# Layer 1 attention: scores and reciprocals of ready pairs issued between the projections, keys scaled by ScalarE

**Profiler page.** One profiled execution on the slowest core, in us unless ns is written; L12 is line 12 of the kernel. 1 busy time (PEld: TensorE's weight loads), 2 busy tenths in 40 slices (PEclk: granted clock), 3 DMA queues, 4 the chain that ended last, 5 costly groups with the idle time before them and its releaser, 6 DMA issues. The chain is left out here.

```text
span 1017.5 us, 18962 instructions
## 1 busy us (share of the span) xinstructions
PE 853.1 (84%) x6148; PEld 725.8 (71%) x6149; DVE 682.7 (67%) x1622; ACT 572.4 (56%) x1490; POOL 241.7 (24%) x243
## 2 busy tenths in 40 slices
PE   6679999999997943999999984958752299999995
PEld 5468888888886832888888872734651179988885
DVE  5658888888886753676767643469647566666772
ACT  4649898898986523456464632451430355556661
POOL 1210111111110001334343420037020235545422
PEclk9769999999999956999999995977655589999998
DMA  9295000000000643556565527400530035555511
GB/s 326 74 250 189 1 0 0 0 0 0 0 0 8 162 101 144 186 166 192 169 188 174 183 40 174 168 1 1 159 109 0 26 122 131 129 129 127 128 21 21
DMA packets 72548, 101.71 MB, mean 100 GB/s; under 512 B 13320, under 2 KB 59945, under 8 KB 72201
## 3 DMA queue, kind: packets, MB, share of 16 engines
q1 hardware_dynamic: 60761, 85.10, 26.2%
q0 software_dynamic: 11520, 15.88, 8.6%
q10 hardware_dynamic: 224, 0.20, 0.1%
HBM read 81.52 MB, written 21.87 MB: 102 GB/s over the span
## 5 line engine op out<-in xcount | busy, mean ns | idle before, releaser
L993 ACT ACTIVATE probs<-psum,neg_max 128x165 f32<-128x165 f32 x384 | 139.6, 483 | 24.6 <-DVE neg_max L896 23.9
L1604 ACT ACTIVATE e_hT<-psum,b1T 128x128 f32<-128x128 f32 x224 | 61.0, 383 | 98.4 <-PE psum L1556 98.4
L896 DVE TENSOR_REDUCE neg_max<-psum 128x3 f32<-128x495 f32 x128 | 85.5, 669 | 42.2 <-PE psum L783 40.4
L1566 PE MATMUL psum<-w,e_hT 128*128 x448 | 101.4, 379 | 1.1 <-ACT e_hT L1604 1.1
L2382 PE MATMUL psum<-e_xT,e_w_parts 128*128 128x512 f32 x384 | 92.6, 400 | 2.1 <-DVE e_xT L2449 2.1
L2395 PE MATMUL psum<-e_w_parts,e_hT_high 128*128 128x256 f32 x512 | 94.0, 284 | 0.0
L1548 PE MATMUL psum<-w_split,e_xT 128*128 128x512 f32 x336 | 85.8, 405 | 7.4 <-DVE e_xT L1636 5.0
L1566 PEld LDWEIGHTS psum<-w,e_hT 128*128 128x128 f32 x448 | 83.0, 190 | 11.5 <-issue 1.3
L2420 ACT ACTIVATE e_h<-psum,e_b1T 128x512 f32<-128x512 f32 x64 | 44.1, 689 | 81.2 <-PE psum L2382 74.0
L2382 PEld LDWEIGHTS psum<-e_xT,e_w_parts 128*128 128x128 f32 x384 | 72.8, 191 | 19.6 <-issue 2.5
L2395 PEld LDWEIGHTS psum<-e_w_parts,e_hT_high 128*128 128x128 f32 x512 | 80.3, 192 | 0.0
(11 more groups left out here) (309 smaller groups left out, 1905.7 us busy)
## 6 DMA issues: line engine op xcount, KB each, us to landing
w_raw<-in_w SPq DMA_DIRECT2D x28, 1024.0 KB, 4.8
expert_w<-in_w SPq DMA_DIRECT2D x16, 1024.0 KB, 7.4
w<-in_w SPq DMA_DIRECT2D x8, 1024.0 KB, 11.7
h<-h SPq DMA_DIRECT2D x4, 720.0 KB, 7.4
h<-h SPq DMA_DIRECT2D x4, 600.0 KB, 6.0
text<-in_txt SPq DMA_DIRECT2D x4, 512.0 KB, 10.8
out<-h SPq DMA_DIRECT2D x2, 1024.0 KB
patches<-in_patches SPq DMA_DIRECT2D x4, 384.0 KB, 4.8
```

The source lines that it names most:

```text
L896: dve.tensor_reduce(nmax[:, u % 4, :], ps[:, ST + u % 4, 0:3 * SEQ] .rearrange("p (s t) -> p s t", s=3), AX.X, ALU.max, negate=True)\
L993: x = act.activation(p[:, u % 4, :, s], ps[:, ST + u % 4, s * SEQ:(s + 1) * SEQ], ACT.Exp, bias=nmax[:, u % 4, s:s + 1])
L1566: last = pe.matmul(ps[:, YB + n, 0:D], hT[:, c, :], w2f[:, bass.ds(e * (FK * D) + c * D, D)], start=(c == 0), stop=(c == FK - 1))
L1604: last = act.activation(hT[:, f * 4 + c, :], ps[:, TB + f, c * 128:(c + 1) * 128], ACT.Gelu, bias=b1T[:, bass.ds(e * FK + f * 4 + c, 1)])
```

**Starting point.**

| what | us |
|---|---|
| median of 3 runs (lowest, highest) | 1020.84 (1017.98, 1022.78) |
| the profiled execution, its span | 1019.27, 1017.5 |
| the attention stage of layer 1 in the trace | 617 to about 718 |
| one pair's scores (L1818, L1822) at the full clock | 1.1 |
| one pair's value products (L1832, L1835, L1839) at the full clock, at half | 2.3, 4.1 |
| VectorE, one pair: value offset L1919, scaling of q or k L1925 or L1930 | 0.95, 0.45 |
| VectorE, one pair: argument L1967, product L1983, mean | 0.53, 0.64 |
| VectorE, eight pairs: product L1983, add back L1988 and L1990 | 5.1, 8.7 |
| VectorE, one tile normalised (L1913) | 0.41 |
| GpSimd, one pair: zeros L1878 and L1880, mask L1884 | 2.3, 1.1 |
| table load of ScalarE with its first use | 1.5 |

**Computes.**

```python
# x: layer-normed tokens (16, 165, 256)
qk = swish(x @ Wqk + bqk)                  # 128 wide
q, k = qk * gamma[0] + beta[0], qk * gamma[1] + beta[1]
v = swish(x @ Wv + bv)                     # 256 wide
sim = q @ k.T / S + bias                   # relative position bias
attn = (1 + erf((sim - mu) / (std * sqrt(2)))) * 0.5
attn = where(future, 0, attn)
h = h + attn @ v
```

**Patch.** The arguments and reciprocals of all eight pairs get buffers of their own (the space comes from an expert tile that is now allocated later). The qk projections and the scores keep one PSUM bank each. TensorE issues the scores of a ready pair before and after each projection from pair 5 on. ScalarE loads the Silu table after the twelfth eviction and interleaves Silu with the remaining evictions, and scales the keys right behind their Silu. VectorE normalises all tiles of the last three groups and issues arguments and reciprocals between the offsets of the later pairs. Shortened by unchanged parts and by the definitions that only move:

```diff
@@ buffers
-        m.w1_parts = sb("e1_w1_parts", [128, 2, 2, DK * F], F32R)
...
             norm_and_attend1(nc, sem, m, d)
+        m.w1_parts = sb("e1_w1_parts", [128, 2, 2, DK * F], F32R)
...
-        work = xn[:].rearrange("p t d -> p (t d)")
-        y, z, r, gl = (work[:, i * 2 * W:(i + 1) * 2 * W].rearrange("p (n w) -> p n w", n=2) for i in range(4))
-        at = work[:, 8 * W:8 * W + 2 * (PAIR + 64)].rearrange("p (n w) -> p n w", n=2)
+        y, r = sb("a1_y", [128, PAIRS, W]), sb("a1_r", [128, PAIRS, W])
+        z, gl = sb("a1_z", [128, 2, W]), sb("a1_gelu", [128, 2, W])
+        at = sb("a1_attn", [128, 2, PAIR + 64])
...
-        XB, BANKS, QB, VB = 0, 2, 2, 4
-        OB, SB = 2, 6
-        REL = QB + 1
+        XB, BANKS, QB, SB, VB = 0, 2, 2, 3, 4
...
-        on_vector = [t for ts in groups for t in (ts[3:] if len(ts) > 3 else ts[2:])]
+        on_vector = [t for g, ts in enumerate(groups) for t in (ts[2:] if g == 0 else ts[3:] if g == 1 else ts)]
@@ TensorE
                 def project(p):
                     pe.wait_ge(xT_ready, 3 * p + 3)
-                    if p >= 2:
-                        pe.wait_ge(qk_raw, p - 1)
...
+                    if p >= 1:
+                        pe.wait_ge(qk_raw, p)
...
                 def scores(p):
-                    if p >= 2:
-                        pe.wait_ge(y_raw, p - 1)
+                    pe.wait_ge(q_sb, p + 1)
+                    pe.wait_ge(k_sb, p + 1)
+                    if p >= 1:
+                        pe.wait_ge(y_raw, p)
...
+                project(4)
                 pe.wait_ge(s_blank, 1)
...
                 scores(0)
...
+                for p in range(5, PAIRS):
+                    for t in range(3 * p + 2, min(3 * p + 5, N)):
+                        turn(t)
+                    scores(2 * p - 9)
+                    project(p)
+                    scores(2 * p - 8)
+                scores(PAIRS - 1)
+                pe.wait_ge(v_sum, PAIRS)
                 for p in range(PAIRS):
-                    if p + 2 < PAIRS:
-                        scores(p + 2)
-                    if p >= 1:
-                        weigh_values(p - 1)
-                weigh_values(PAIRS - 1)
+                    weigh_values(p)
@@ GpSimd
+                for p in range(6):
+                    gather_remainders(p)
                 find_zeros(0)
...
+                gather_remainders(6)
+                find_zeros(1)
+                find_zeros(2)
+                gather_remainders(7)
+                apply_mask(0)
+                find_zeros(3)
+                apply_mask(1)
+                find_zeros(4)
+                apply_mask(2)
+                for p in range(5, PAIRS):
+                    find_zeros(p)
+                    apply_mask(p - 2)
+                apply_mask(PAIRS - 2)
+                apply_mask(PAIRS - 1)
@@ VectorE
-                scale_k(0)
-                for p in range(1, PAIRS):
-                    scale_k(p)
-                    scale_q(p - 1)
-                scale_q(PAIRS - 1)
+                offset_v(3)
+                scale_pair(0)
+                scale_pair(1)
+                scale_pair(2)
+                offset_v(4)
...
                 argument(0)
-                for p in range(PAIRS):
-                    if p + 1 < PAIRS:
-                        argument(p + 1)
-                    reciprocal(p)
-                    if p >= 1:
-                        attention(p - 1)
-                    if p >= 2:
-                        add_back(p - 2)
-                attention(PAIRS - 1)
+                scale_pair(3)
+                argument(1)
+                scale_pair(4)
+                reciprocal(0)
+                offset_v(5)
+                argument(2)
+                reciprocal(1)
+                argument(3)
+                scale_pair(5)
+                reciprocal(2)
+                offset_v(6)
+                argument(4)
+                reciprocal(3)
+                argument(5)
+                scale_pair(6)
+                offset_v(7)
+                argument(6)
+                scale_pair(7)
+                reciprocal(4)
+                argument(7)
+                reciprocal(5)
+                dve.wait_ge(attn_blank, 1)
+                attention(0)
+                attention(1)
+                reciprocal(6)
+                add_back(0)
+                attention(2)
+                add_back(1)
+                attention(3)
+                reciprocal(7)
+                for p in range(4, PAIRS):
+                    add_back(p - 2)
+                    attention(p)
                 add_back(PAIRS - 2)
                 add_back(PAIRS - 1)
@@ ScalarE
+                def silu_qk(p):
                     cols = slice(p * PAIR, (p + 1) * PAIR)
...
+                    act.wait_ge(qk_raw, p + 1)
+                    act.activation(q[:, cols], q[:, cols], ACT.Silu).then_inc(qk_sb, 1)
+                    act.wait_ge(qk_sb, p + 1)
+                    act.activation(k[:, cols], q[:, cols], ACT.Identity, bias=cst[:, 4:5], scale=cst[:, 2:3]).then_inc(k_sb, 1)
...
+                load_table(act, m, ACT.Silu)
+                keep(12)
+                silu_qk(0)
+                silu_qk(1)
+                keep(13)
+                silu_qk(2)
+                keep(14)
+                keep_raw(3)
+                silu_v(0)
+                keep(15)
+                silu_qk(3)
+                keep(16)
+                silu_v(1)
+                for p in range(4, PAIRS - 1):
+                    keep(3 * p + 5)
+                    keep_raw(p)
+                    silu_qk(p)
+                    if p < PAIRS - 2:
+                        keep(3 * p + 6)
+                        keep(3 * p + 7)
+                    silu_v(p - 2)
+                silu_v(PAIRS - 3)
+                keep_raw(PAIRS - 1)
+                silu_qk(PAIRS - 1)
+                silu_v(PAIRS - 2)
+                silu_v(PAIRS - 1)
                 load_table(act, m, ACT.Gelu, 2)
                 for p in range(PAIRS):
                     phi(p)
```

More of the change, by code:

```diff
@@ L1721, in norm_and_attend1 @@
         ps = m.ps
-        XB, BANKS, QB, VB = 0, 2, 2, 4
-        OB, SB = 2, 6
-        REL = QB + 1
+        XB, BANKS, QB, SB, VB = 0, 2, 2, 3, 4
         STD = float(np.sqrt(0.25 * np.pi))
         MU = float(np.sqrt(0.5))
-        RAW = PAIRS - 2
-        on_vector = [t for ts in groups for t in (ts[3:] if len(ts) > 3 else ts[2:])]
+        on_vector = [t for g, ts in enumerate(groups) for t in (ts[2:] if g == 0 else ts[3:] if g == 1 else ts)]
         on_scalar = [t for t in range(N) if t not in on_vector]
@@ L1777, in project @@
                     pe.wait_ge(xT_ready, 3 * p + 3)
-                    if p >= 2:
-                        pe.wait_ge(qk_raw, p - 1)
-                    if p == 1:
-                        pe.wait_ge(rel_sb, 1)
+                    if p >= 1:
+                        pe.wait_ge(qk_raw, p)
                     for c in range(DK):
-                        last = pe.matmul(ps[:, QB + p % 2, 0:PAIR], wqk[:, c, :], m.xT[:, c, p * PAIR:(p + 1) * PAIR],
+                        last = pe.matmul(ps[:, QB, 0:PAIR], wqk[:, c, :], m.xT[:, c, p * PAIR:(p + 1) * PAIR],
                                          start=(c == 0), stop=(c == DK - 1))
@@ L1798, in project @@
                     last.then_inc(v_ps, 1)
[L1800 to L1811, removed]
                 def scores(p):
-                    if p >= 2:
-                        pe.wait_ge(y_raw, p - 1)
+                    pe.wait_ge(q_sb, p + 1)
+                    pe.wait_ge(k_sb, p + 1)
+                    if p >= 1:
+                        pe.wait_ge(y_raw, p)
                     for b in range(2):
                         o = (2 * p + b) * SEQ
-                        pe.matmul(ps[:, SB + p % 2, b * SEQ:(b + 1) * SEQ], k[:, o:o + MAIN], q[:, o:o + SEQ],
+                        pe.matmul(ps[:, SB, b * SEQ:(b + 1) * SEQ], k[:, o:o + MAIN], q[:, o:o + SEQ],
                                   start=True, stop=True)
@@ L1821, in scores @@
                         o = (2 * p + b) * SEQ
-                        last = pe.matmul(ps[64 * b:64 * b + REM, SB + p % 2, PAIR:W], k[:, o + MAIN:o + SEQ],
+                        last = pe.matmul(ps[64 * b:64 * b + REM, SB, PAIR:W], k[:, o + MAIN:o + SEQ],
                                          q[:, o + MAIN:o + SEQ], start=True, stop=True)
@@ L1826, in weigh_values @@
                 def weigh_values(p):
-                    n, bank = p % 2, OB + 2 * (p % 2)
+                    n, bank = p % 2, VB + 2 * (p % 2)
                     pe.wait_ge(attn, p + 1)
+                    pe.wait_ge(v_sb, p + 1)
                     if p >= 2:
@@ L1841, in weigh_values @@
                     last.then_inc(o_ps, 1)
+                for t in range(5):
+                    turn(t)
+                pe.wait_ge(w_in, 16 * 7)
+                pe.wait_ge(rel_wide, 1)
```

(157 more changed lines are left out.)

**Forecast.** TensorE was to bound the attention stage's first half, VectorE its second; walking both queues gave a gain of 12 us, half-speed value products 8.5, and 10.5 was taken: 1010.3 us, between 1003.5 and 1015.5.

**After the run.** The edit saved 0.68% of the run time.

The changed kernel takes 1013.37 us, median of 6 runs (1010.50 to 1015.62), against 1020.50 us for the kernel before (median of 6). The ratio is 0.9932, with a 95% interval of 0.9907 to 0.9957: it is faster by 7.1 us, between 4.4 and 9.5.

What follows compares the result with a forecast made beforehand.

Steps and rivals of the forecast that it cites:

- Direction and mechanism: Attention stage of layer 1: arguments and reciprocals start near 656, once pair 4 is projected; faster by over 0.5%, chance 0.87.
- project 7 should therefore end near 677 instead of 669: End of the last pair's projection on TensorE, given as trace time in us, later because of the added score groups.
- eight score groups of 1.1 us: Extra TensorE work placed among the projections: eight groups of attention scores, 1.1 us each.
- 12 us at the full clock: Gain from walking TensorE's and VectorE's queues through: the attention stage ends at about 706.
- 8.5 us with two value products at half clock: Gain if the first two value products take 4.1 us each after TensorE idles; the end comes near 709.5.
- The gain, 10.5 us forecast: Gain taken for the whole kernel, giving 1010.3 us.
- The clock before the value products: TensorE idles from about 680 to 685 before the first value product; the first two may then run at half speed.
- The way to the slower side: ScalarE's and VectorE's strict orders delay eight projections by 1.5 us or more, clock falls: 1022 us; slower has chance 0.03.
- The keys' scaling, counted as 3.5 us off VectorE: Scaling of the attention keys leaves VectorE's queue, sparing it 3.5 us.
- VectorE's work of 43.6 us from 656 on: VectorE's remaining work in the attention stage; it can't end before 700, a gain of 18 us at the very best.

**Why the prediction was right in its direction and range, and where it missed.**

**Direction and mechanism: right.** It said that scores, arguments and reciprocals would move into the stretch where the projections bound TensorE and VectorE idled, and that this pays. The kernel went from 1020.5 to 1013.4 us, and with all eight reciprocals put back behind the last argument it took 1016.8 us. So the overlap of the reciprocals is about half of the gain, and the rest is left, by subtraction, for the other work that was moved.

**Main cause of the measured outcome.** The work behind the projections shrank from 49.3 to 31.5 us of the stage (17.8 us), since four reciprocals, six arguments, most scalings and Silus were done before the projections ended; and the projections themselves ended 13.7 us later. The stage shortened by the difference, 4.0 us in the two traces, 7.1 us by the medians.

**The step that failed: the time that TensorE needs to the end of the projections ("project 7 should therefore end near 677 instead of 669").** That is 60 us into the stage, 8 us later than before; it ended at 65.8, 13.7 us later. The prediction counted TensorE's own extra work, eight score groups of 1.1 us, and put the stalls at nothing. Estimated from the starts in the two traces, the 13.7 us are about 2.0 us by which pair 4's projection already began later (36.1 us into the stage instead of 34.1), 5.3 us for score groups, 3.4 us of waits before scores, and 2.7 us of half clock behind them. Only six groups, not eight, stand ahead of the end of the last projection, and each pushed the next work back by 0.85 to 0.93 us.

The waits and the half clock are what made it miss: it walked the queues of TensorE and VectorE, and not GpSimd's. There the replacement of pair 1's zeros stood behind the gathering of pair 6's remainders and so began at 667.12, though its argument was written by 661.8 and GpSimd was free from 663.1; VectorE idled 2.83 us before pair 1's reciprocal, the argument behind it came late, TensorE waited 0.78 and 2.60 us, and the clock fell in the middle of a stretch that had run at 2.4 GHz. With these two GpSimd instructions exchanged, and nothing else, the projections ended 60.2 us into the stage and the kernel took 1010.2 us. The Trainium skill says in "PSUM — Partial Sum Buffer", section "Engine vs sequencer instructions", that the queues of ScalarE, VectorE and GpSimd are strict FIFO; the traces agree: GpSimd idled for 3.61 us with a ready instruction behind a waiting one.

**That the exchanged order meets the forecast (60.2 us where 60 was said, 1010.2 us where 1010.3 was said) is partly luck.** At the projections, two score groups too many, and each too long, stood in for the 2.0 us at pair 4 and for a wait of 0.7 us that were counted at nothing. In the total, the 10.5 us lie between the prediction's own 12 us at the full clock and 8.5 us with two value products at half clock, with no working for the point between; with the exchange the stage was 8.7 us shorter than before, with one value product at half clock.

**The gain, 10.5 us forecast, 7.1 measured: too large by about that stall.** The exchange gave 3.2 us by the medians and 4.7 us in the traces. It did not end the stalls of this kind: with it, pair 3's zeros waited behind pair 7's remainders, VectorE idled 3.64 us and TensorE 2.18 us.

**The clock before the value products: right, also in size.** The prediction put the idle time of TensorE there at 5 us, the first two products at 4.1 us each, and the price at 3.5 us (12 less 8.5). Measured were 4.52 us idle, 4.1 and 3.9 us, and with nine extra matmuls in the gap all eight products took 3.5 us less and the kernel 1009.8 us. The forecast itself took up only 1.5 of these 3.5 us (12 less 10.5). The Trainium skill's "TensorE: Matmul & The Clock Gate", section "What's actually happening", puts it this way round: the throttled state is the default, and activity releases it. The traces agree: between 692 and 700 the granted clock was 0.54 after the idle gap and 1.00 when the gap was filled.

**The way to the slower side: partly there.** It feared that the strict orders of ScalarE and VectorE would hold up each of the eight projections by 1.5 us or more. Ahead of the score waits told above, one was held up by about so much, pair 4's: TensorE waited 0.57 and 0.83 us before its transposes, and with the keys' scaling back on VectorE it followed pair 3's in 5.06 us instead of 6.40. So the key scalings in ScalarE's queue made that delay; the table load and the Silus stood there in both kernels. Pairs 1 to 3 followed each other in 5.06 us instead of 4.80; the single bank for the qk projection fits that, since each now starts right after ScalarE's eviction of the pair before, but no run took it apart. The clock did fall during pair 7's projection.

**The keys' scaling, counted as 3.5 us off VectorE, was no term of its own.** Put back on VectorE it left the stage at 97.7 us against 97.3: what it cost ScalarE at pair 4 and what it spared VectorE came to nothing that can be told. VectorE's work of 43.6 us from 656 on, the prediction's lower bound for the end, never came into play: it idled for 5.4 us before reciprocals and 7.0 us before add backs.

**What to carry to other kernels.**

When work of five engines is interleaved by hand, walk all the queues, the idlest engine's too: an instruction that is ready but stands behind one that waits costs as much as a busy engine, and here one exchanged pair in the queue of GpSimd, busy for 30.6 of the stage's 97.3 us, was worth 3 us. Where the overlap goes through a single buffer (here one score bank), any lateness of its reader comes back as a wait of the bounding engine, so compare the end of the stretch that received the work as well as the end of the one that gave it. An idle gap of TensorE before a chain of matmuls can cost more than the gap: here 4.5 us of idling was followed by 3.5 us lost to half clock. Filling the gap gave these back; ordering the first inputs earlier gave back 0.8 us of them in one trace.

**What the runs showed of the hardware.**

- Waits of 0.78 and 2.60 us within five, in a stretch that was dense before, went with a fall to 1.2 GHz: one group of scores took 0.80 us ahead of them and 1.44 behind. With a wait of only 0.70 us at that place the clock stayed at 2.4 GHz, and fell later, behind waits of 2.18 and 1.01 us.
- A value product group took 4.1 us at 1.2 GHz and 2.2 at 2.4 GHz; a chain of eight paid 3.5 us for starting at the lower level.
- GpSimd took 1.46 us for the comparison with a scalar and product (L1874) and 0.83 to 0.97 us for an addition of two tensors of the same 128x367 shape (L1876).
- A 128x256 matmul in fp32 with its own weight load took 0.45 us at a granted clock of 1.00 when issued back to back (8.04 us for 18, 4.15 for nine), so nine filled a gap of 4.5 us and eighteen overran it.
